# Delta attention with 32-column products of the inverse, a softplus addition on Pool, and a new order on all engines

### Which function is being tuned?

```python
q, k, v = (short_conv(x @ W.T, conv) for W, conv in ...)   # 4 taps over time, then silu
v_hat = k @ Wsv.T; e = v_hat - v
s = stack([l2(e), l1(e), 1 - cos(v_hat, v)])               # per token and head
beta = sigmoid(mlp_b(s)); amp = mlp_a(s)
g = -exp(A_log) * softplus(k / |k| * amp + dt_bias)        # decay of each key channel
def step(S, inp):                                          # over the 64 tokens
    q_t, k_t, v_t, g_t, b_t = inp
    S = S * exp(g_t)[..., None]
    delta = (v_t - k_t @ S) * b_t
    S = S + outer(k_t, delta)
    return S, (q_t * scale) @ S
o = rmsnorm(o) * norm_w * sigmoid(gate); x = x + o @ Wo.T
```

### Which lines change?

Three things.

Products of the inverse. At level l only the lower block of every pair (the first s of each 2s columns) of W can be changed, and at the last level only rows 32 to 63. `product_t` now takes these 32 columns alone as its moving operand (`lower(...)`), `copy_t` copies 32 columns per sequence, `product_x` writes 32 columns, and `next_w` subtracts on 32 columns. In the last level, where T is the weights, its upper 32 columns stay zero from one memset at the start.

Softplus. The last addition, `lnu + rest`, moves from VectorE to Pool, behind `add_positive`. It waits there for `add_positive` and for `softplus_rest`.

Order. The four step functions are written anew.

```diff
-        ps_t, ps_x = (ps_tx[:, m * 4 * S:(m + 1) * 4 * S] for m in range(2))
+        ps_t, ps_x = (ps_tx[:, m * 4 * HALF:(m + 1) * 4 * HALF] for m in range(2))
...
+        def lower(ap, s):
+            return ap.rearrange("p (n two s) -> p n two s", two=2, s=s)[:, :, 0, :]
...
+                def softplus_sum(B):
+                    pool.wait_ge(sems["pos_added"], B.n)
+                    hold(sems["soft_ready"], nth(B, 3, 2))
+                    nc.gpsimd.tensor_tensor(lnu, lnu, rest, ALU.add).then_inc(sems["soft_ready"], 1)
...
+                first(nc.vector.memset(T[:, :, :], 0.0))
...
-                def softplus_sum(B):
-                    dve.wait_ge(sems["soft_ready"], nth(B, 3, 2))
-                    dve.wait_ge(sems["pos_added"], B.n)
-                    nc.vector.tensor_tensor(lnu, lnu, rest, ALU.add).then_inc(sems["soft_ready"], 1)
...
-                        nc.vector.tensor_tensor(W[i][:, 0, :, :], W[i][:, 0, :, :], less, ALU.subtract).then_inc(sems["w_sub"], 1)
+                        s = 2 ** l
+                        left = W[i][:, 0, :, :].rearrange("p j (n two s) -> p j n two s", two=2, s=s)[:, :, :, 0, :]
+                        nc.vector.tensor_tensor(left, left, less.rearrange("p j (n s) -> p j n s", s=s), ALU.subtract).then_inc(sems["w_sub"], 1)
...
-                        nc.vector.tensor_tensor(W[i][:, 1, :, :], W[i][:, 1, :, :], less, ALU.subtract).then_inc(sems["w_step"], 1)
+                        nc.vector.tensor_tensor(W[i][:, 1, :, HALF:S], W[i][:, 1, :, HALF:S], less, ALU.subtract).then_inc(sems["w_step"], 1)
...
                 def vector_step(A, B, C, D, E):
+                    if D:
+                        masked(D, 5)
+                    if B:
+                        errors(B)
...
-                    nc.scalar.copy(T[:, :, :], ps_t.rearrange("p (j n) -> p j n", j=4)).then_inc(sems["t_ready"], 1)
+                    nc.scalar.copy(T[:, :, 0:HALF], ps_t.rearrange("p (j n) -> p j n", j=4)).then_inc(sems["t_ready"], 1)
...
                 def scalar_step(A, B, C, D, E):
+                    if E:
+                        copy_t(E, 5)
+                    if B:
+                        silu(B, KEY, 1)
...
-                        last = nc.tensor.matmul(ps_t[rows, j * S:(j + 1) * S], NT[rows, l - 1, j, :], W[i][rows, 0, j, :], start=True, stop=True)
+                        last = nc.tensor.matmul(ps_t[rows, j * HALF:(j + 1) * HALF], NT[rows, l - 1, j, :], lower(W[i][rows, 0, j, :], 2 ** l), start=True, stop=True)
...
-                            last = nc.tensor.matmul(out, W[i][rows, 1, j, :], T[rows, j, :], start=True, stop=True)
+                            last = nc.tensor.matmul(out, W[i][rows, 1, j, :], T[rows, j, 0:HALF], start=True, stop=True)
...
-                            last = nc.tensor.matmul(out, T[rows, j, :], W[i][rows, 1, j, :], start=True, stop=True)
+                            last = nc.tensor.matmul(out, T[rows, j, :], W[i][rows, 1, j, HALF:S], start=True, stop=True)
```

More of the change, by code:

```diff
@@ L2532, in scalar_step @@
                 def scalar_step(A, B, C, D, E):
+                    if E:
+                        copy_t(E, 5)
+                    if B:
+                        silu(B, KEY, 1)
+                        silu(B, VALUE, 2)
+                        silu(B, QUERY, 3)
+                    if C:
+                        decay_sizes(C)
+                    if A:
+                        first_tap(A, KEY, 1)
+                    if C:
+                        decay_logs(C)
+                    if E:
+                        deltas_out(E)
+                    if D:
+                        copy_t(D, 1)
                     if B:
@@ L2539, in scalar_step @@
                     if B:
+                        squares(B)
+                    if E:
+                        normed(E)
+                        gate(E)
+                    if B:
                         sums_out(B)
-                    if D:
-                        copy_t(D, 1)
+                    if A:
+                        first_tap(A, VALUE, 2)
                     if B:
                         turned_sums(B)
-                    if E:
-                        normed(E)
                     if C:
                         values(C)
-                    if E:
-                        gate(E)
                     if D:
                         copy_t(D, 2)
-                    if A:
-                        first_tap(A, KEY, 1)
+                        copy_t(D, 3)
                     if B:
@@ L2557, in scalar_step @@
                     if D:
-                        copy_t(D, 3)
+                        copy_t(D, 4)
+                    if A:
+                        first_tap(A, QUERY, 3)
                     if B:
@@ L2561, in scalar_step @@
                         beta_and_amp(B)
-                    if D:
-                        copy_t(D, 4)
-                    if B:
-                        decay_sizes(B)
-                    if A:
-                        first_tap(A, VALUE, 2)
-                    if B:
-                        decay_logs(B)
-                    if D:
-                        copy_t(D, 5)
-                    if A:
-                        first_tap(A, QUERY, 3)
-                        silu(A, KEY, 1)
-                        silu(A, VALUE, 2)
-                        silu(A, QUERY, 3)
-                        squares(A)
-                    if D:
-                        deltas_out(D)
                 run_units(act, scalar_step)
@@ L2751, in tensor_step @@
                 def tensor_step(A, B, C, D, E):
+                    if A:
+                        projection(A, KEY, 1)
+                    if B:
+                        value_guess(B)
+                    if E:
+                        deltas(E)
+                        gate_product(E)
+                    if D:
+                        product_t(D, 1)
+                    if C:
+                        turn_values(C)
+                    if E:
+                        outputs(E)
+                    if D:
+                        product_x(D, 1)
+                    if A:
+                        projection(A, VALUE, 2)
+                        projection(A, QUERY, 3)
+                    if B:
+                        sums(B)
+                    if C:
+                        level_product(C, 0)
+                    if B:
+                        turn_sums(B)
+                    if E:
+                        turn_outputs(E)
                     if D:
@@ L2794, in tensor_step @@
                     if D:
-                        deltas(D)
-                    if A:
-                        value_guess(A)
+                        product_t(D, 3)
+                        product_x(D, 3)
+                    if C:
+                        level_product(C, 3)
+                    if D:
+                        product_t(D, 4)
+                    if B:
+                        turn_features(B)
+                    if C:
+                        level_product(C, 4)
+                    if B:
+                        hidden_layer(B)
+                    if D:
+                        product_x(D, 4)
+                    if C:
+                        level_product(C, 5)
+                    if B:
+                        second_layer(B)
+                    if D:
+                        product_t(D, 5)
+                    if B:
+                        spread(B)
                     if E and E.i == 1:
@@ L2800, in tensor_step @@
                     if D:
[L2801 to L2815 removed]
+                        product_x(D, 5)
                 run_units(pe, tensor_step)
```

155 lines of the change are left out of this document (49 added, 106 removed).

### What does the profiler show before the change?

One profiled execution on the slowest core, in us unless ns is written; L12 is line 12 of the kernel. 1 busy time (PEld: TensorE's weight loads), 2 busy tenths in 40 slices (PEclk: granted clock), 3 DMA queues, 4 the chain that ended last, 5 costly groups with the idle time before them and its releaser, 6 DMA issues. The chain is left out here.

```text
span 8199.2 us, 201722 instructions
## 1 busy us (share of the span) xinstructions
PE 6635.7 (81%) x71072; PEld 4742.2 (58%) x71073; DVE 5436.6 (66%) x11534; ACT 4031.7 (49%) x7817; POOL 2661.4 (32%) x4595
## 2 busy tenths in 40 slices
PE   5666999987727888888888888888888888799484
PEld 4556899964414555555555555555555555588442
DVE  5556666654237777777777777777778877544464
ACT  1112333321216666666666666666666666355121
POOL 0000000012124455454554554554555555200402
PEclk7777888888958888888988898988889988688597
DMA  0000000011210000000000000000000000000212
GB/s 28 0 0 15 5 4 4 4 43 55 88 42 12 14 11 13 13 11 13 13 11 13 11 13 13 13 11 13 11 13 13 13 11 14 8 10 8 95 61 92
DMA packets 136074, 172.62 MB, mean 21 GB/s; under 512 B 29104, under 2 KB 110096, under 8 KB 135184
## 3 DMA queue, kind: packets, MB, share of 16 engines
q1 hardware_dynamic: 122896, 135.34, 5.4%
q0 software_dynamic: 13056, 35.67, 1.4%
HBM read 128.74 MB, written 42.21 MB: 21 GB/s over the span
## 5 line engine op out<-in xcount | busy, mean ns | idle before, releaser
L1365 POOL MEMSET m_earlier<- 128x64 f32 x2 | 0.3, 152 | 2233.1 <-POOLq L2850 2233.1
L2693 PEld LDWEIGHTS d_ps_tx<-d_W,d_NT 64*64 64x64 f32 x10240 | 384.8, 145 | 398.8 <-issue 398.7
L2615 PE MATMUL d_ps_kv<-d_xnT,d_wqkv 128*128 (+1 forms) x1024 | 594.6, 710 | 4.2 <-DVE d_y L2235 3.2
L2235 DVE SCALAR_TENSOR_TENSOR d_y<-d_ps_kv,d_head,d_y 128x504 f32<-128x504 f32 (+2 forms) x768 | 556.3, 724 | 62.8 <-ACT d_y L2456 44.0
L2275 DVE TENSOR_TENSOR d_kq<-d_qkv,d_pre 128x512 f32<-128x512 f32 x768 | 530.4, 691 | 96.1 <-issue 92.9
L2321 DVE TENSOR_TENSOR d_W<-d_W,d_ps_tx 128x256 f32<-128x256 f32 x512 | 214.2, 418 | 458.3 <-PE d_ps_tx L2705 458.3
L2693 PE MATMUL d_ps_tx<-d_W,d_NT 64*64 64x64 f32 x10240 | 473.0, 236 | 49.6 <-DVE d_W L2321 39.9
L2680 PEld LDWEIGHTS d_ps_level<-d_kq,d_ks 128*64 128x64 f32 x10240 | 420.9, 166 | 150.3 <-DVE d_kq L2275 101.4
L2680 PE MATMUL d_ps_level<-d_kq,d_ks 128*64 128x64 f32 x10240 | 496.9, 257 | 3.3 <-DVE d_kq L2275 3.3
L2153 POOL TENSOR_TENSOR d_lnu<-d_lnu,d_z 128x512 f32<-128x512 f32 x128 | 163.1, 1275 | 1019.9 <-ACT d_lnu L2497 1019.9
L2119 POOL TENSOR_TENSOR d_roots<-d_radicand,d_power 128x20 f32<-128x20 f32 x128 | 459.8, 3592 | 10.0
(11 more groups left out here) (462 smaller groups left out, 17846.9 us busy)
## 6 DMA issues: line engine op xcount, KB each, us to landing
d_wqkv<-in_d_wqkv SPq DMA_DIRECT2D x128, 384.0 KB, 3.1
m_xg<-m_rows_in SPq DMA_DIRECT2D x144, 128.0 KB, 2.0
m_rows_out<-m_ye SPq DMA_DIRECT2D x144, 128.0 KB, 1.7
b_ctx<-in_ctx SPq DMA_DIRECT2D x64, 128.0 KB, 2.0
d_wg<-in_d_wg SPq DMA_DIRECT2D x128, 64.0 KB, 2.7
x_sb<-in_x SPq DMA_DIRECT2D x8, 512.0 KB, 7.5
m_wgu<-in_m_wgu SPq DMA_DIRECT2D x2, 2048.0 KB
out<-x_sb SPq DMA_DIRECT2D x8, 512.0 KB, 5.7
```

What stands on the lines that cost most here:

```text
L2235: ins = nc.vector.scalar_tensor_tensor(out3, in3, head[A.i][:, tap:tap + 1], out3, ALU.mult, ALU.add)
L2615: last = nc.tensor.matmul(ps_qkv[j], wqkv[u.i][:, j, kt, :], xnT[:, kt, tokens(u)], start=(kt == 0), stop=(kt == KT - 1))
L2693: last = nc.tensor.matmul(ps_t[rows, j * S:(j + 1) * S], NT[rows, l - 1, j, :], W[i][rows, 0, j, :], start=True, stop=True)
```

### What were the times without the change?

| | |
|---|---|
| median of three runs | 8161.44 us |
| profiled execution, its own time | 8200.94 us |
| its span | 8199.2 us |
| busy in the span: PE, DVE, ACT, POOL | 81%, 66%, 49%, 32% |
| first and last `value_guess` | 2427.2 and 7030.3 us |

### What did the forecast say?

VectorE's queue was taken to set a 33.3 us loop, with 2.9 us a unit lost to the lower clock. New loop 32.1 plus 1.9 gives 34.0 against 36.2: 279 us off 8200.9, less 39.5, say 7880; range 7650 to 8190.

### What happened to the run time?

Change in run time: -2.8%.

The changed kernel took 7937.74 us (median of four runs, 7936.15 to 7939.69) against 8167.26 for the kernel before (8159.08 to 8182.43): a ratio of 0.972, with an interval of 0.970 to 0.974. The profiled execution has a span of 7935.7 us, 263.5 less than before. So the direction was forecast and the time lies inside the range, 58 us above the number given. The loop at the higher clock level was taken too long, the loss by the lower level too small.

What follows compares the result with a forecast made beforehand.

Steps and rivals of the forecast that it cites:

- The loop at the higher clock level: Delta stage, full-clock period of a unit: 32.1 us against 33.3 before, 31.7 plus 0.4 for the odd steps.
- the loss by the lower level: Delta stage, time lost to the 1.2 GHz clock: 1.9 us a unit, between 0 and the 2.9 of before.
- The narrow products: Inverse on 32 columns: 0.4 us of PE time freed a unit, at most 0.9; 0 in the loop.
- The softplus addition: Moved to Pool: 1.28 to 1.78 us there, no cost; 0.7 us a unit at the most if norm_scale is late.
- The order: Delta stage: breaks the old VectorE loop; the new one runs through ScalarE's queue up to squares, then PE's sums.
- the extra for the output projection: Odd steps: its second part delays the next first_tap by 0 to 1.99 us, taken as 0.8, 0.4 a unit.
- the fall stays in the even steps: PE's clock should still drop in even steps, where 3.6 us stay idle; in odd steps 1.6 stays.
- The clock that holds: Rival: PE's idle pieces so spread that it stays at 2.4 GHz; 32.1 us a unit, 7640 us, chance 0.14.
- The slower rival: The clock stays low for longer and PE becomes the bound; at 0.82, 37.4 us a unit, 8313; chance 0.15.
- The third: Rival, nothing to measure: the order gains 1.2 us, the lower clock takes it back; 8137 to 8185, chance 0.09.
- What was to show it: Signs: no table load before silu, gapless ScalarE, PE waiting for it at sums and outputs, 32 us at full clock.
- the signs of being wrong: PE waiting over 1 us a unit for VectorE at product_t or level products, decays waiting for Pool, clock under 0.84.

Runs made afterwards that it cites:

- o_old: The changed kernel with the four step orders of the kernel before; 32-column products and the softplus sum on Pool stay: 8406.3 us, ratio 1.0269.
- n_wide: The changed kernel with the inverse's products, the copy of T and the subtractions on 64 columns again: 7749.4 us, ratio 0.9468.
- pe_wide: The changed kernel with only TensorE's two products of the inverse back on 64 columns; copy and subtractions stay on 32: 7704.2 us, ratio 0.9405.
- s_vector: The changed kernel with the last softplus addition on VectorE again, ahead of the inverse's first step: 7935.9 us, ratio 0.9694.
- the duplicates: Changed kernel, inverse on 64 columns, one operation computed twice: ScalarE's square of KEY 7748.0 us, VectorE's decay input 7787.2, ScalarE's absolute value 7825.6.
- fill: The changed kernel with seven unread 256-column products added in every even step where TensorE waits: 7822.3 us, ratio 0.9552.
- pe_fill_late: The changed kernel with TensorE's inverse products on 64 columns, the second output projection part moved later, and seven unread products in even steps: 7584.6 us, ratio 0.9283.
- o_narrow: The kernel before, own order and softplus sum on VectorE, with only the inverse's products, copy and subtractions on 32 columns: 8364.2 us, ratio 1.0213.

### Why was the prediction right, and where it was not?

**What bounded the kernel before.** That the loop of 33.3 us ran over VectorE's queue rests on the trace before and was not tested by itself. o_old takes the addition off that queue and got slower, but no unit of it ran wholly at 1.00, so it does not tell the loop from the clock.

**The narrow products.** This step failed. The forecast priced them at 0, between 0 and 0.9 us of PE's time saved, and looked at the duration of a pass alone. The duration was right: eight products took 0.66 us in place of 0.68 at the higher level, 0.3 us a unit for ten such groups where 0.4 was taken. The price was not among the bounds, since it came by the clock: 188 us with all three engines, 233 us for TensorE's products by themselves, 1.8 us a unit (233 / 127), a loss. The copy (267 ns, forecast 0.27 us) and the subtraction (288 ns, forecast 280) were right in size, but not worth nothing: 45 us, most of it in the odd units, whose loop fell from 32.56 us (n_wide) to 31.97 (pe_wide).

**The softplus addition.** Right: 1.27 us on Pool, where the forecast had 1.28 to 1.78, and no cost (s_vector). The forecast's estimate from the Trainium skill (GPSIMD Engine Reference, Engine selection), 2.8 us, does not agree with this row. The ratio of two does: the forecast doubled a VectorE row that contention had lengthened, and against the 0.69 us of s_vector Pool's 1.27 is nearly twice as long. In the old order the same edit cost about 42 us, so it is the order that hides it, as argued.

**The order.** Right in kind, and larger than forecast: n_wide, which holds the order and the moved addition, is 432 us faster than the kernel before beside it (8181.7 - 7749.4), where the forecast gave the whole change 279. Of its 3.54 us a unit (36.17 - 32.63) some 1.7 are the loop at the higher level, 33.3 to (32.56 + 30.70) / 2 = 31.6, and some 1.8 the loss by the lower one, 2.8 to 1.0; the forecast had 1.2 and 1.0. The sum for the loop at the higher level, 32.1 us, was 0.7 too long: pe_wide's two kinds of units give (31.97 + 30.78) / 2 = 31.4. In the even steps it was 0.9 too long (31.7 against 30.78). In n_wide's even unit the stretch from `turn_features` at 4447.55 to `sums` at 4466.59 took 19.0 us where the forecast had 19.6, and the rest 11.7 where it had 12.1. In the odd steps the extra for the output projection was too small, 0.8 against 1.2 (pe_wide) and 1.9 (n_wide). And the odd units' loop is not ScalarE's, as the duplicates showed.

**The clock.** The loss was forecast at 1.9 us a unit, less than before. With pe_wide's loop it was 34.13 - 31.4 = 2.7, hardly less than before. So the loop was forecast 0.7 us too long and the clock's loss 0.8 too small, and the period came out at 34.0 against 34.13 by these two errors: that was luck. That the fall stays in the even steps was half right. Between 3000 and 6700 us the changed kernel's list of clock changes has 54 falls that begin 1.4 to 2.0 us ahead of an even step's `turn_features`; they hold 737 us at the lower level, and in fill the falls around it hold 331. But 55 more begin 1.7 to 4.9 us behind an odd step's, among them the one that caught the second part of the output projection (3.52 us); they hold the other 280 us. In pe_wide, with 64 columns, no fall begins in an odd step (3000 to 6500 us). Before, 51 of 133 falls began up to 5 us behind the wait for `deltas`, which the forecast did not count.

**From the profile to the median.** The forecast took 39.5 us off, since the profiled execution of before was that much longer than its median. The profiled execution of the change has a span of 7935.7 us and the median is 7937.7: the difference did not carry over. This is most of the 58 us.

**The rivals.** The clock that holds did not come, but was to be had: 31.34 us a unit in pe_fill_late, at 7584.6 us, below the 7640 worked out for it. The slower rival (the lower level spreads and the kernel ends above the old time) did not come with the new order; a time of its size is what the narrow products give in the old one, 8364 us with a stage's clock of 0.83. That PE became the bound there, as this rival had it, is not shown: it was busy 86% of the stage (3194.66 of 3700 us). The third, that the order is neutral and the rest small, is refuted by o_old against the change: 469 us.

**What was to show it.** The table load in front of `silu` is gone, and the waits for ScalarE at `outputs` and `sums` are there, but at 0.3 us in every second unit, not 1.3 and 0.6. ScalarE does not run without a gap: it waits 1.6 us a unit for the KEY projection. This hangs on the lower clock: in n_wide 14.6 us of the 176.6 are left. Of the signs of being wrong none came: PE waits 0.8 us a unit (85.7 / 108) for VectorE in front of `product_t`, and the stage's clock is 0.86.

### What carries over to other kernels?

An edit that gives TensorE less to do can cost time where its instructions take as long as before: compare the granted clock of the stage before and after, not the durations alone. Test each part of a combined change apart; here a gain of 432 us hid a loss of 188. And compare loops in units that ran wholly at one clock level, since a unit's mean mixes the loop with the clock, as the mean of a group of instructions does.

### What did the runs show of the hardware?

- A pass of the same product of the inverse with 32 instead of 64 moving columns took 221 against 224 ns at the higher clock level, and the granted clock of the stage went from 0.94 to 0.86 (pe_wide and the change, 3000 to 6500 us), from 0.88 to 0.83 in the old order (before and o_narrow, whose copy and subtractions are narrow too).
- Useless products in idle stretches of TensorE made the kernel faster: 115 us (fill), and 72 us on top of the two other edits, where the lower level disappeared (low share 0.115 to 0.000).
- A VectorE operation of 0.42 us over 512 columns took 1.42 and 0.69 us beside a multiplication on Pool: it ended 0.28 and 0.27 us behind it, having begun 0.1 and 0.8 us into it. Where it began 0.04 us ahead of Pool's (one case each in pe_wide and fill) it took 0.42 us, and Pool's took 1.49 in place of 1.25. The Trainium skill (GPSIMD Engine Reference, Specifications) says that the two engines share an interface to SBUF; these rows agree.
